# Two self attentions: the sums of a pair move ahead of the transposes of the next pair on TensorE

## The edit

In the loop over the pairs, `weigh(i - 1)` is issued on TensorE in front of `transpose_probs(i)`, where it stood behind it. The product with the bias of the values stays behind the transposes of pair 0, and the wait for the folded bias stays in front of `weigh(1)`. Nothing else changes; the other engines keep their programs.

```diff
--- before.py
+++ after.py
@@ -1379,15 +1379,15 @@
                 for i in range(PAIRS):
                     if i + 2 < PAIRS:
                         scores(i + 2)
+                    if i:
+                        if i == 2:
+                            pe.wait_ge(bias_ready[L], 1)
+                        weigh(i - 1)
                     transpose_probs(i)
                     if i == 0:
                         for sem_ready, count in values_all:
                             pe.wait_ge(sem_ready, count)
                         T.matmul(bank[1][:, 0:D], vbias.to_broadcast([P, P]), w, start=True, stop=True).then_inc(bias_psum[L], 1)
-                    else:
-                        if i == 2:
-                            pe.wait_ge(bias_ready[L], 1)
-                        weigh(i - 1)
                 project_half(0)
                 weigh(PAIRS - 1)
                 project_half(1)
```

## The program it belongs to

```python
# layer 0: 16 heads of 8, no mask
zn = (z - mu) / jnp.sqrt(var + 1e-05) * ln_w + ln_b
qkv = (zn @ W_qkv + b_qkv).reshape(b, n, 3, H, DH)
...
scores = jnp.einsum('bhqd,bhkd->bhqk', q, k) * scale
attn = jax.nn.softmax(scores, axis=-1)
msa = jnp.einsum('bhqk,bhkd->bhqd', attn, v)
...
out = msa_cat @ W_proj + b_proj
# layer 1: 16 heads of 8, 4 heads of keys and values, rotated, causal
scores = jnp.einsum('bhqd,bhkd->bhqk', q, k) / jnp.sqrt(jnp.float32(HD))
...
scores = jnp.where(causal[None, None], scores, -jnp.inf)
attn = jax.nn.softmax(scores, axis=-1)
ctx = jnp.einsum('bhqk,bhkd->bhqd', attn, v)
...
return out @ Wo + bo
```

## The kernel as it stood

| what | value |
|---|---|
| time, median of 3 runs | 1059.27 us (1056.37 to 1064.1) |
| the profiled execution, its own time | 1056.52 us |
| its span in the profile | 1054.7 us |
| TensorE busy, matmuls | 983.4 us (93%) |
| VectorE busy | 749.3 us (71%) |
| ScalarE busy | 628.0 us (60%) |
| GpSimd busy | 342.8 us (33%) |
| transposes of the probabilities (L1343), layer 0, first and last start | 26.9 and 51.4 us |
| transposes of the probabilities (L1343), layer 1, first and last start | 888.0 and 917.8 us |

### Its profile

How to read it: one execution, slowest core, us unless ns; L and a number is a source line. 1 busy time by engine, 2 the same in 40 slices (tenths; PEclk the granted TensorE clock), 3 DMA queues, 4 the chain that set the end, 5 groups by cost and what they waited for, 6 DMA issues and landing times.

```text
span 1054.7 us, 18968 instructions
## 1 busy us (share of the span) xinstructions
PE 983.4 (93%) x6498; PEld 815.2 (77%) x6498; DVE 749.3 (71%) x1724; ACT 628.0 (60%) x1408; POOL 342.8 (33%) x310
## 2 busy tenths in 40 slices
PE   6888899999999999999999999998999978789987
PEld 4554788988988988988988988987579964457757
DVE  4844878878878878878878878875176676644387
ACT  3533766766766766766766766764067754325464
POOL 7203043243233233233233233230046535510041
PEclk9999999999999999999999999999999999899998
DMA  5000001001001001001001001000184530059000
GB/s 144 2 31 30 29 30 59 29 29 58 29 29 58 29 29 58 29 30 57 29 30 57 29 31 57 29 1 20 31 236 142 163 96 23 2 180 288 1 1 18
DMA packets 25584, 59.49 MB, mean 56 GB/s; under 512 B 2981, under 2 KB 16293, under 8 KB 25541
## 3 DMA queue, kind: packets, MB, share of 16 engines
q1 hardware_dynamic: 25540, 58.91, 17.7%
HBM read 58.44 MB, written 0.46 MB: 56 GB/s over the span
## 4 chain that ended last, share of the span: by engine, by line
PE 74%; DVE 15%; issue 4%; ACT 3%; POOL 2%; DMA 1%; SPq 1%; DVEq 0%; POOLq 0%; ACTq 0%
PE psum L1450 13%; PE psum L1442 7%; PE psum L1458 6%; PE psum L1460 6%; PE psum L1459 6%; PE psum L1444 6%; PE psum L1443 6%; DVE work L1032 3%; PE psum L1533 2%; PE psum L1549 2%; PE psum L1657 2%; PE psum L1677 2%; DVE pTB_lo L1048 2%; PE psum L1665 1%; PE psum L1602 1%
## 5 line engine op out<-in xcount | busy, mean ns | idle before, releaser
L1032 DVE TENSOR_REDUCE work<-psum 128x1 f32<-128x500 f32 x336 | 224.7, 676 | 103.7 <-PE psum L1444 103.7
L731 ACT ACTIVATE work<-psum,work 128x500 f32<-128x500 f32 x336 | 223.0, 679 | 46.3 <-DVE work L1034 46.3
L1450 PEld LDWEIGHTS psum<-ident_sb,work 128*125 128x125 f32 x1344 | 193.7, 187 | 22.7
L1450 PE MATMUL psum<-ident_sb,work 128*125 128x128 f32 x1344 | 196.7, 273 | 0.0
L1442 PE MATMUL psum<-cT_hi,q_hi 128*128 128x500 f32 x336 | 152.5, 454 | 11.0 <-ACT work L731 8.7
L738 ACT ACTIVATE pTB_hi<-psum 125x512 fp32r<-125x512 f32 x192 | 111.3, 598 | 79.3 <-PE psum L1450 77.0
L1444 PE MATMUL psum<-cT_hi,q_lo 128*128 128x500 f32 x336 | 130.8, 389 | 0.0
L1443 PE MATMUL psum<-cT_lo,q_hi 128*128 128x500 f32 x336 | 130.5, 388 | 0.0
L738 ACT ACTIVATE pTA_hi<-psum 125x512 fp32r<-125x512 f32 x144 | 86.1, 598 | 72.7 <-PE psum L1450 71.4
L1048 DVE TENSOR_TENSOR pTB_lo<-psum,pTB_hi 125x512 fp32r<-125x512 f32 x192 | 119.8, 680 | 5.0 <-ACT pTB_hi L738 5.0
L517 POOL CAST cn_hi<-craw 125x768 fp32r<-125x768 f32 x32 | 26.4, 824 | 221.6 <-PE psum L1460 120.1
(11 more groups left out here) (262 smaller groups left out, 1877.7 us busy)
## 6 DMA issues: line engine op xcount, KB each, us to landing
craw<-ctx_in SPq DMA_DIRECT2D x16, 750.0 KB
ctraw<-ctxT_in SPq DMA_DIRECT2D x16, 750.0 KB, 4.2
ect<-ctxT_in SPq DMA_DIRECT2D x16, 750.0 KB, 5.9
ecr<-ctx_in SPq DMA_DIRECT2D x16, 672.0 KB
w1s<-w_in SPq DMA_DIRECT2D x8, 256.0 KB, 3.7
w2s<-w_in SPq DMA_DIRECT2D x8, 256.0 KB, 3.6
ecr<-ctx_in SPq DMA_DIRECT2D x16, 78.0 KB
fw_sb<-fw_in SPq DMA_DIRECT2D x2, 512.0 KB, 5.1
```

The costliest lines, as they stand in the source:

```text
L731: A.activation(prow[t % 2][:, c * CW:(c + 1) * CW], bank[c][:, 0:CW], ACT.Exp, bias=nmax[:, t % 2:t % 2 + 1], accum_out=csum[:, t, c:c + 1 ...
L1032: V.reduce_max(cmax[:, t % 2, c:c + 1], bank[c][:, 0:CW], AX.X).then_inc(chunk_max, 1)
L1450: ins = T.transpose(bank[3 + c][0:KW, j * P:(j + 1) * P], prow[t % 2][:, (CB * c + j) * KW:(CB * c + j + 1) * KW], ident[:])
```

## Expected

The prediction took VectorE to bound layer 0 and a two-pair loop through the sums to bound layer 1; gains of 0.5 + 5.2 + 1.0 = 6.7 us gave 1052.5 us, range 1048 to 1057.5.

## Measured

The edit saved 1.0% of the run time.

| | kernel before | changed kernel |
|---|---|---|
| time, median | 1061.43 us (1056.37 to 1064.1, 4 runs) | 1048.0 us (1046.24 to 1049.1, 4 runs) |
| span of the profiled execution | 1054.7 us | 1044.4 us |

The ratio is 0.9897, with an interval of 0.9865 to 0.993: faster by 1.0%. 1048.0 us lies on the lower end of the predicted range of 1048 to 1057.5. The forecast of 1052.5 was a gain of 6.7 us; the two profiles differ by 10.3, and the two medians by 13.4.

What follows compares the result with a forecast made beforehand.

Steps and rivals of the forecast that it cites:

- the loop of layer 1: Layer 1 self attention: sums behind the next pair's transposes close an 8.4 us two-pair loop; new order gains 5.2 us.
- five steps at 3.43 us: Layer 1, pairs 2 to 7: VectorE's 1.09 + 1.09 + 1.25 sets the pace, 17.2 us instead of 22.4.
- nearly as long: Layer 1: GpSimd's work per pair, 2 x 1.69 = 3.38 us, beside VectorE's 3.43 us.
- The end of layer 1: Mask addition of pair 7 to update of X: 8.4 us becomes 7.4, another 1.0 us gained.
- the steady 3.3 us a pair: Layer 0 self attention: VectorE works without idle and its 3.3 us a pair stay.
- the feared cost of evictions standing right before the sums: Layer 0, strongest way to slower: 1.1 us over seven pairs (7.7 us), layer 1 returning only 5, gives 1062 us.
- estimate of 3.05 us for the loop of transposes, eviction and sums: Layer 0: this loop takes about 3.05 us a pair, so VectorE's 3.3 us stay.
- 0.5 us at the end: End of layer 0: of VectorE's 2.0 us wait for the sums of pair 6, about 0.5 us is gained.
- the stages behind start from the updated X and move along: Stages after each self attention: they start from the updated X and shift with it; no further gain was counted.

## Afterwards

### Why the prediction was right, and where its sum was short

**The main cause is the loop of layer 1, and the prediction named it.** It said: VectorE waits there for the sums, which stand behind the next pair's transposes and so behind its exponential, and this closes a loop over two pairs of 8.4 us; with the sums in front, VectorE's own work sets the pace. In both profiles of the changed kernel the mask additions of pairs 2 and 7 lie 16.54 us apart, where it was 22.39: 5.85 us less. With the new order in layer 1 alone it was 16.55 and the kernel took 1050.34 us beside 1057.14. With the sums still in front but made to wait for that exponential, it was 19.05 and the kernel took 1052.24 us beside 1057.14. At full clock two pairs take 8.38 us in the old order, 7.48 with the sums in front but waiting for the exponential, and 6.62 (2 x 3.31) in the new order: the place behind the transposes and the wait for the exponential cost about 0.9 us each over two pairs. And with extra products on TensorE in its waits, the old order kept its 8.39 us for two pairs: it was the order, not an idle TensorE.

**The size of this term was near by luck.** The prediction took 5.2 us, and 5.85 were measured between the two profiles. It took five steps at 3.43 us, the sum of the durations of VectorE's rows; measured are 3.31, as two of the four rows of a pair begin about 0.1 us before the one ahead of them has ended by the profile. Layer 0's own period before, 3.31 us for four rows of nearly the same lengths, had shown it. Over five steps that is 0.6 us too little gain. On the other side, about 0.5 of the 22.4 us that it started from were TensorE's half clock from 909 us on, as the last two pairs took 8.90 us and the two before them 8.38. So at full clock the order is worth about 5.3 us here, and the two errors nearly cancel. GpSimd was rightly named as nearly as long: it has no gap in the new loop either, at 3.29 us a pair. The row given for its subtraction is the spreading of a later pair's keys; the subtraction also takes 1.69 us.

**The end of layer 1**, from the mask addition of pair 7 to the first update of X, was counted at 7.4 us and measured at 7.36 in the profile in which TensorE was at 2.4 GHz there; in the other it was 8.92, with the sums and transposes at 1.2 GHz from 906 to 911 us. The 8.4 us that the count started from had TensorE at half clock up to 917 us, so how much of the 1.0 us between them is the order is not shown.

**Layer 0: bound by VectorE as said, but the gain there was mis-sized.** The prediction expected the steady 3.3 us a pair to stay, and they did (13.28 and 13.25 us over four pairs), so the feared cost of evictions standing right before the sums, 1.1 us a pair, did not come. (The four rounded durations that it added make 3.4; 3.31 is the distance of starts.) Its estimate of 3.05 us for the loop of transposes, eviction and sums holds: in the changed kernel the transposes of pairs 1, 2 and 3 start at 31.39, 34.34 and 37.37 us, 2.95 and 3.03 apart, before VectorE's 3.31 set the pace. For the gain, it expected 0.5 us at the end and took nothing for the start. Measured are 1.06 at the end and 0.66 at the start, where VectorE's first normalisation had also waited 0.56 us for sums behind the transposes of pair 1. The stage fell by 1.75 us (32.31 to 30.56). That these 1.75 us reach the time is not shown: with the new order in layer 0 alone the kernel took 1059.31 us beside 1057.14, ratio 1.0008 (0.9985 to 1.0032), while 1.75 us less would be 0.9983, just outside that interval.

**The step that failed is "the stages behind start from the updated X and move along".** They moved, but not all unchanged: the sum was 6.7 us, the two stages gave 7.06, and the profiles differ by 10.3. The rest, but for 0.33 us ahead of the first reduction, is TensorE's clock in stages that the change does not touch: at 100 to 104 and 940 to 944 us the granted clock was 0.57 before, and 1.00 in the same work after. In a second profile of the changed kernel such stretches lay elsewhere, at 94 to 102 and 934 to 938 us. The prediction had no term for this. With it the gain came out at 1.0%, just past the 1% above which the prediction had put a chance of only 0.10, and the time on the very end of its range: that the range held it is luck. Over the executions beside the experiments and those of the changed kernel, the mean granted clock was 0.9803 before (42 executions) and 0.9837 after (10). The executions of the kernel before fall by 0.95 us for each 0.001 of clock, so this difference is worth 3.4 x 0.95 = 3.2 us, and at equal clock the changed kernel is 7.1 us faster, near the 7.06 of the two stages. This split is a reading of means, not an experiment: set against the 11 executions beside them alone, the second six executions of the changed kernel are 8.8 us faster at equal clock. The stages' own times hold stretches at half clock too.

The Trainium skill's page "TensorE: Matmul & The Clock Gate", section "Part 1: The HAM clock gate", says that how many matmuls run at the low clock at a kernel's start differs from run to run of the same kernel. If the like holds for later stretches, those outside the stages are no fixed part of the change; the two profiles of the changed kernel agree, with a stretch at 56 to 61 us in one and one at 94 to 102 in the other.

**What stays open** is why the mean clock rises. It is higher in the kernels with the new order in layer 1 (0.9825 to 0.9838 in three kernels, 19 executions) than without it (0.9803 and 0.9805, 52 executions), so it goes along with that order. That the order raises it is not shown: the four executions of layer 1 alone lie between 0.978 and 0.986. That a busier TensorE in layer 1 does it was tested: with the old order and 27 extra products there the clock was 0.9821, as high as some of these, but the time did not fall measurably (ratio 0.9993, 0.9977 to 1.0008).

### What to carry to other kernels

Where an engine in the middle of a pipeline waits for a result, follow what stands in front of that result on its engine: here the sums were ready to run, but stood behind work that waited for two other engines, and this turned a chain into a loop over pairs. Put work whose inputs are there ahead of work that waits for the next item, and take the new period from a stage whose engine is already without gaps (3.31 us), not from a sum of durations. Where TensorE's granted clock differs between executions of one kernel (0.975 to 0.985 here), compare the stage that was changed, from the trace, and look there for stretches at half clock too, on both sides. Hold the whole time against the mean granted clock of the executions before the rest is put down to the change.

### What was unexpected of the hardware

TensorE's granted clock fell to half with TensorE far from idle: in the kernel before it was busy 7.64 of the 12 us from 896 to 908 us, with no wait of its matmuls above 2.1 us, and 8 us at a mean clock of 0.57 followed (909 to 917 us), in which the transposes of a pair took 1.95 us where they take 1.08. The Trainium skill's page "TensorE: Matmul & The Clock Gate", section "A second HAM failure mode: psum-queue depth-cycling", says that short idle times between groups of matmuls can send the clock back and forth between its two levels; this trace agrees, by the numbers just told, but does not show the cause. At the same work the clock fell in one execution and not in another: the changed kernel's first profile has a stretch at 906 to 911 us in the end of layer 1, its second has none between 877 and 917 us.
